# Values times film weights once, context times that per batch, and row statistics a turn ahead, in the selective attention stage of a one-core kernel

**Trace summary.** One profiled execution on the slowest core, in us unless ns is written; L12 is line 12 of the kernel. 1 busy time (PEld: TensorE's weight loads), 2 busy tenths in 40 slices (PEclk: granted clock), 3 DMA queues, 4 the chain that ended last, 5 costly groups with the idle time before them and its releaser, 6 DMA issues. The chain is left out here.

```text
span 4436.7 us, 70562 instructions
## 1 busy us (share of the span) xinstructions
PE 4068.3 (92%) x23248; PEld 3212.8 (72%) x23248; DVE 3231.7 (73%) x7695; ACT 2273.5 (51%) x5395; POOL 575.3 (13%) x1096
## 2 busy tenths in 40 slices
PE   6997997999789999999999999999999679999788
PEld 5886775777567787787777777777787457667565
DVE  6995666766757777777777777777776588888457
ACT  3554664555346556555655556556564134444244
POOL 1331001010320000000000000000023323333111
PEclk9998998999889999999999999999999589999999
DMA  3001000000000000000000000000001100000011
GB/s 97 0 0 38 0 0 1 0 0 0 15 7 1 2 4 2 5 1 5 1 2 5 2 5 1 2 5 2 2 1 44 33 1 1 0 0 0 5 37 39
DMA packets 34246, 40.38 MB, mean 9 GB/s; under 512 B 6270, under 2 KB 30470, under 8 KB 33930
## 3 DMA queue, kind: packets, MB, share of 16 engines
q1 hardware_dynamic: 33196, 36.90, 2.8%
q10 hardware_dynamic: 800, 0.33, 0.0%
HBM read 32.76 MB, written 4.19 MB: 8 GB/s over the span
## 5 line engine op out<-in xcount | busy, mean ns | idle before, releaser
L1724 ACT ACTIVATE global_prob_t_high<-psum 128x512 fp32r<-128x512 f32 x960 | 569.7, 600 | 590.1 <-PE psum L1838 590.1
L1632 DVE TENSOR_TENSOR global_prob_t_low<-psum,global_prob_t_high 128x512 fp32r<-128x512 f32 x960 | 657.0, 690 | 250.5 <-ACT global_prob_t_high L1724 236.6
L1638 DVE TENSOR_REDUCE global_top<-psum 128x1 f32<-128x480 f32 x1024 | 666.7, 658 | 111.9 <-PE psum L1798 106.6
L1796 PE MATMUL psum<-global_prob_t_high,global_v_low 128*128 128x512 f32 x960 | 455.8, 475 | 0.8
L1796 PE MATMUL psum<-global_k_high,global_q_low 128*128 128x480 f32 x1024 | 391.1, 382 | 16.9 <-ACT spare L1745 14.5
L1798 PE MATMUL psum<-global_k_high,global_q_high 128*128 128x480 f32 x1024 | 391.7, 383 | 0.0
L1797 PE MATMUL psum<-global_k_low,global_q_high 128*128 128x480 f32 x1024 | 389.2, 380 | 0.0
L1797 PE MATMUL psum<-global_prob_t_low,global_v_high 128*128 128x512 f32 x960 | 379.6, 395 | 0.0
L1798 PE MATMUL psum<-global_prob_t_high,global_v_high 128*128 128x512 f32 x960 | 379.3, 395 | 0.0
L1745 ACT ACTIVATE spare<-psum,global_bias 128x480 f32<-128x480 f32 x512 | 337.1, 663 | 16.6 <-DVE global_bias L1641 15.1
L1745 ACT ACTIVATE global_prob<-psum,global_bias 128x480 f32<-128x480 f32 x512 | 337.0, 661 | 1.4
(11 more groups left out here) (470 smaller groups left out, 8471.0 us busy)
## 6 DMA issues: line engine op xcount, KB each, us to landing
x_res<-in_x SPq DMA_DIRECT2D x8, 512.0 KB, 9.9
moe_we<-in_expert_t SPq DMA_DIRECT2D x8, 512.0 KB, 7.6
out<-x_res SPq DMA_DIRECT2D x16, 256.0 KB, 2.1
cho_wqkv<-in_L_ffn_Wqkv SPq DMA_DIRECT2D x2, 1536.0 KB
self_ctx_t<-in_ctx_t SPq DMA_DIRECT2D x2, 1440.0 KB, 13.9
sel_w<-in_L_xattn_W SPq DMA_DIRECT2D x2, 1024.0 KB, 11.0
global_ctx_t<-in_ctx_t SPq DMA_DIRECT2D x1, 1440.0 KB
sel_ctx_t<-in_ctx_t SPq DMA_DIRECT2D x1, 1440.0 KB
```

Of the source, the lines that this page charges most:

```text
L1632: dve.tensor_tensor(dst, psum, high.bitcast(F32), ALU.subtract).then_inc(ready.sem, 1)
L1638: ins = dve.tensor_reduce(top[:, c:c + 1], w.psum[:, c, 0:chunk], AX.X, ALU.max)
L1724: act.activation(dst, psum, ACT.Copy).then_inc(ready.sem, 1)
L1796: pe.matmul(to, lhs_low, rhs_high, start=start, stop=False)
```

**Starting point.**

| what | value |
|---|---|
| median of 3 runs | 4438.66 us (4436.61 to 4439.12) |
| the profiled execution | 4439.32 us, span 4436.7 us |
| busy in the whole span | PE 4068.3 us (92%), DVE 3231.7 us (73%), ACT 2273.5 us (51%), POOL 575.3 us (13%) |

**Task.**

```python
Q = (x_text @ Wq).reshape(Bb, Tt, H, DH)
K = (x_vision @ Wk).reshape(Bb, Gg, H, DH)
scores = jnp.einsum('bthd,bghd->bhtg', Q, K) / np.sqrt(DH).astype(np.float32)
...
topv, topi = jax.lax.top_k(scores, K_TOP)
probs = jax.nn.softmax(topv, axis=-1)
...
attn_mean = attn.mean(axis=1)
V = x_vision @ Wv
c_t = jnp.einsum('btg,bgd->btd', attn_mean, V)
c_t = c_t * text_mask[..., None]
x = layernorm(x_text, g_norm_in, b_norm_in)
scale_in, shift_in = jnp.split(c_t @ W_film_in + b_film_in, 2, axis=-1)
x = x * (1.0 + mod_gate * scale_in) + mod_gate * shift_in
y = s4d(x, log_dt, A_re, A_im, C_re, C_im, D_skip)
scale_out, shift_out = jnp.split(c_t @ W_film_out + b_film_out, 2, axis=-1)
y = y * (1.0 + mod_gate * scale_out) + mod_gate * shift_out
xt = x_text + y
h = layernorm(xt, g_ffn, b_ffn)
h = jax.nn.gelu(h @ W1 + b1, approximate=False) @ W2 + b2
xt = xt + h
return layernorm(xt, g_norm_out, b_norm_out)
```

**Modification.** Before the first batch's choice is over, TensorE turns Wv, multiplies it by both film matrices and keeps the product (`v_film`). For each batch it multiplies the context by `v_film` in two halves (`ctx_film`), and the films come from the averages times `ctx_film`; a row of ones under the averages meets a row of film biases under `ctx_film`. Values, `c_t` and their copies are gone, and the film matrices are loaded when the stage starts, into room that the hidden layer uses later. Row statistics of a batch (M) are taken one turn before its scores, which adds a turn to the pipeline; ScalarE normalises at the head of its turn, and VectorE's output product for `done` goes behind the base rows of T.

```diff
-    v = [sb(f"v{n}", [NCTX, D]) for n in range(2)]
+    wv_t = sb("wv_t", [P, DK, 2, CP])
+    v_film = sb("v_film", [CP, 2, 4 * D])
+    ctx_film = [sb(f"ctx_film{n}", [NCTX + 1, 4 * D]) for n in range(2)]
...
-    mean_t = sb("mean_t", [NCTX, LANES, P])
-    c_t = sb("c_t", [P, DK, LANES, P])
+    mean_t = sb("mean_t", [NCTX + 1, LANES, P])
...
+        for n in range(-3, 2):
+            iteration((n + 3, (n + 3) % 2), (n + 2, n % 2) if n >= -2 else None, (n + 1, (n + 1) % 2) if n >= -1 else None,
+                      (n, n % 2) if n >= 0 else None, n - 1 if n >= 1 else None)
...
+        @block.sync
+        def _(sp):
+            io = w.io
+            for n, end in enumerate(("in", "out")):
+                sp.dma_start(film[:, n, :, :], io[f"L3_xattn_W_film_{end}"].rearrange("(k p) n -> p k n", p=P)
+                             ).then_inc(film_loaded.sem, 16)
+                for p in range(2):
+                    sp.dma_start(ctx_film[p][NCTX:NCTX + 1, FILM_AT[f"film_{end}"]],
+                                 io[f"L3_xattn_b_film_{end}"].partition_broadcast(1)).then_inc(film_loaded.sem, 16)
+            for s in range(LANES):
+                sp.dma_start(mean_t[NCTX:NCTX + 1, s, :], io["upto"][0:1, :]).then_inc(film_loaded.sem, 16)
+
...
                 if done is not None:
                     scale_rows(pool, chain, "b", 2 * done + 1)
-                if T:
-                    scale_rows(pool, chain, "a", T[0])
-                    scale_normed_rows(pool, chain)
+                if M:
+                    i, p = M
+                    need(pool, "xl_ready", i - 1)
+                    scale_rows(pool, chain, "a", i)
+                    need(pool, "u_base", i - 2)
+                    scale_normed_rows(pool, chain, p)
...
-                if T:
-                    stats("a", T[0], x_tile(T[0]))
-                if done is not None:
-                    need(dve, "yn_ready", done)
-                    link(dve.tensor_tensor(y, y, rows["g_norm_out"][:, :].unsqueeze(1).to_broadcast([P, LANES, D]),
-                                           ALU.mult))
-                    need(dve, "x_biased", done)
-                    dve.tensor_tensor(both_tiles(done), both_tiles(done), y, ALU.add).then_inc(sig("x_updated").sem, 1)
+                if M:
+                    i, p = M
+                    need(dve, "rstd_normed", i - 1)
+                    stats("a", i, x_tile(i))
...
+                if done is not None:
+                    need(dve, "yn_ready", done)
+                    link(dve.tensor_tensor(y, y, rows["g_norm_out"][:, :].unsqueeze(1).to_broadcast([P, LANES, D]),
+                                           ALU.mult))
+                    need(dve, "x_biased", done)
+                    dve.tensor_tensor(both_tiles(done), both_tiles(done), y, ALU.add).then_inc(sig("x_updated").sem, 1)
...
+            def keep_ctx_film(i, p, n):
+                need(act, "ctx_film_psum", 2 * i + n)
+                act.activation(ctx_film[p][0:NCTX, n * 2 * D:(n + 1) * 2 * D], w.psum[0:NCTX, 4 + n, :],
+                               ACT.Copy).then_inc(sig("ctx_film_ready").sem, 1)
...
                 if T:
                     i, p = T
+                    need(act, "rstd_a", i)
+                    need(act, "base_ready", i - 2)
+                    normalise("a", lambda s: w.x_res[:, i * LANES + s, :], xl[p]).then_inc(sig("xl_ready").sem, 1)
                     need(act, "kv_ready", i)
-                    act.activation(k_t[:, :], w.psum[:, 0, 0:NCTX], ACT.Copy)
-                    act.activation(v[p][:, :], w.psum[0:NCTX, 0, P:P + D], ACT.Copy).then_inc(sig("kv_copied").sem, 1)
+                    act.activation(k_t[:, :], w.psum[:, 0, 0:NCTX], ACT.Copy).then_inc(sig("kv_copied").sem, 1)
                 if F:
                     i, p = F
...
-                if F:
-                    i, p = F
-                    need(act, "c_psum", i)
-                    act.activation(c_t[:, :, :, :], w.psum[:, 3, :].rearrange("p (k l t) -> p k l t", k=DK, t=P),
-                                   ACT.Copy).then_inc(sig("c_ready").sem, 1)
...
-                if now:
-                    i, p = now
-                    need(act, "rstd_b", 2 * i)
-                    normalise("b", lambda s: xt[:, s, :], h).then_inc(sig("h_ready").sem, 1)
-                    need(act, "h_t_psum", i)
-                    act.activation(h_t, w.psum[:, 7, :].rearrange("p (k l t) -> p k l t", k=DK, t=P),
-                                   ACT.Copy).then_inc(sig("h_t_ready").sem, 1)
+                if T and isinstance(T[0], int) and T[0] == 0:
+                    keep_v_film()
...
+                if now:
+                    i, p = now
+                    need(act, "rstd_b", 2 * i)
+                    normalise("b", lambda s: xt[:, s, :], h).then_inc(sig("h_ready").sem, 1)
+                if T:
+                    keep_ctx_film(T[0], T[1], 0)
+                if now:
+                    i, p = now
+                    need(act, "h_t_psum", i)
+                    act.activation(h_t, w.psum[:, 7, :].rearrange("p (k l t) -> p k l t", k=DK, t=P),
+                                   ACT.Copy).then_inc(sig("h_t_ready").sem, 1)
+                if T:
+                    keep_ctx_film(T[0], T[1], 1)
...
-            def films(i, n, name):
+            def films(i, p, name):
                 for s in range(LANES):
-                    bank = w.psum[:, 2 + s, :]
-                    pe.matmul(bank, ones_r[:, :], row_parts[:, ROW_AT[name]], start=True, stop=False)
-                    for k in range(DK):
-                        last = pe.matmul(bank, c_t[:, k, s, :], film[n][:, k, :], start=False, stop=(k == DK - 1))
+                    last = pe.matmul(w.psum[:, 2 + s, :], mean_t[:, s, :], ctx_film[p][:, FILM_AT[name]],
+                                     start=True, stop=True)
                 last.then_inc(sig(f"{name}_psum").sem, 1)
...
+            def values_by_film():
+                pe.wait_ge(film_loaded.sem, all_film_loaded)
+                for c in range(DK):
+                    for k in range(2):
+                        at = (c * 2 + k) * CP
+                        last = pe.transpose(w.psum[:, 6, at:at + CP], wv[:, k, c * P:(c + 1) * P], w.ident[0:CP, 0:CP])
+                last.then_inc(v_psum.sem, 1)
+                pe.wait_ge(v_ready.sem, v_ready.count(0))
+                for n in range(2):
+                    for k in range(2):
+                        for c in range(DK):
+                            last = pe.matmul(w.psum[0:CP, 4 + 2 * n + k, :], wv_t[:, c, k, :], film[:, n, c, :],
+                                             start=(c == 0), stop=(c == DK - 1))
+                        last.then_inc(v_psum.sem, 1)
+                pe.wait_ge(v_ready.sem, v_ready.count(4))
+
+            def ctx_by_film(i, n):
+                for k in range(2):
+                    last = pe.matmul(w.psum[0:NCTX, 4 + n, :], ctx_b[:, k, :], v_film[:, k, n * 2 * D:(n + 1) * 2 * D],
+                                     start=(k == 0), stop=(k == 1))
+                last.then_inc(sig("ctx_film_psum").sem, 1)
...
+                if F:
+                    need(pe, "mean_t_ready", F[0])
...
-                if F:
-                    i, p = F
-                    need(pe, "mean_t_ready", i)
-                    for k in range(DK):
-                        last = pe.matmul(w.psum[:, 3, k * LANES * P:(k + 1) * LANES * P],
-                                         v[p][:, k * P:(k + 1) * P], mean_t[:, :, :], start=True, stop=True)
-                    last.then_inc(sig("c_psum").sem, 1)
...
                 if F:
                     i, p = F
-                    if isinstance(i, int) and i == 0:
-                        pe.wait_ge(rows_ready.sem, rows_ready.count(0))
-                    need(pe, "c_ready", i)
-                    films(i, 0, "film_in")
+                    need(pe, "film_out_ready", i - 1)
+                    need(pe, "ctx_film_ready", 2 * i + 1)
+                    films(i, p, "film_in")
+                if T and isinstance(T[0], int) and T[0] == 0:
+                    values_by_film()
+                if T:
+                    ctx_by_film(T[0], 0)
...
+                if T:
+                    ctx_by_film(T[0], 1)
...
                     for c in range(4):
+                        if T and c < 2:
+                            need(pe, "ctx_film_ready", 2 * T[0] + c)
...
-                    films(i, 1, "film_out")
...
-                        pe.matmul(w.psum[:, 4 + s, 0:D], ones_r[:, :], row_parts[:, ROW_AT["b2"]],
-                                  start=True, stop=False)
+                        pe.matmul(w.psum[:, 4 + s, 0:D], ones_r[:, :], row_parts[:, :], start=True, stop=False)
```

(101 more changed lines are left out.)

**Outcome.** Change in run time: -1.2%.

The change takes the kernel from 4437.64 to 4382.75 us (medians of four runs each; ratio 0.9876, 95% interval 0.9859 to 0.9893): 54.9 us faster, where 33 us were forecast, and below the forecast's range (4390 to 4428 us). In the profiled executions the span falls from 4436.7 to 4377.6 us.

The account below looks back on a forecast made before the run. VectorE was taken to set the 38.7 us turn, so only its idle time could be won. 30 us from turns, minus 3 at the start, plus 6 in the last turns made 33 us: 4406 us, between 4390 and 4428.

Parts of the forecast that it names:

- 2.0 us a turn from waits: Middle of the selective stage: the change takes only VectorE's idle time, 2.0 us a turn over 15 turns, 30 us.
- 1.47 us for the normalised rows: Steady turn: VectorE's wait ahead of the output norm's product goes, with statistics a turn ahead and the product moved; 1.47 us.
- some 0.5 us of small waits: Steady turn: VectorE's small waits go as well, some 0.5 us.
- the 0.97 us ahead of the inverse transform: Steady turn: this VectorE wait shrinks or stays, since VectorE and TensorE both get there earlier; 0.97 us before.
- shorter film products: Film products behind the top-k: half as many passes per film, eight more a batch for context times film; worth nothing.
- The first exponentials: Stage start: they wait behind 24 half-clock TensorE passes, about 23 us against some 14 us of room; about 9 us late.
- Copying the context after the measuring: First turn: its context is copied only after the measuring, costing 3 us.
- waits of 3.09 and 4.02 us: Second turn: both waits are lost in return for the late start, 3.09 and 4.02 us.
- Last turns: End of the stage, chains without a top-k: they lose film passes and a copy, some 6 us gained.
- the shorter bias rows: Offset against the costs at the start: shorter bias rows save about 2 us.

**Why the prediction was too small.**

**Main cause of the measured time.** The new order of work does most of it: row statistics taken a turn ahead, ScalarE's normalising at the head of its turn, and the output product moved behind the base rows. Put into the old kernel alone it took 36.4 us off (39.6 us in the stage's trace). VectorE no longer stands behind ScalarE's normalised rows (27.4 us of waits in the stage fell to 2.7) and the inverse transform (23.0 to 4.6).

The forecast had this mechanism: 2.0 us a turn from waits, measured 2.15. That the size came out is partly luck. The forecast added 1.47 us for the normalised rows and some 0.5 us of small waits, and counted the 0.97 us ahead of the inverse transform at nothing. In a steady turn the 1.47 and the 0.97 us went, and small waits of 0.2 to 0.7 us stayed.

**Step that failed: shorter film products "worth nothing while VectorE leads".** They end the film earlier, so GpSimd's base add (the film's shift added to the normalised rows) starts earlier: 1.12 us ahead of a VectorE product of two SBUF inputs in a steady turn, in place of 0.20 us. That add had been holding the product up. The product lasted 2.08 us in the steady turns and 1.16 us once the add was out of its way; 11.0 us in the stage, which the forecast did not have. Moving only that add in the old kernel took 8.5 us off; the new films with the old order gave 6.4 us. The root of the miss was taking 33.77 us of busy time in a turn for work: 0.92 us of it was waiting for GpSimd.

The Trainium skill bears on this: "SBUF — State Buffer", section "SBUF: two separate sides", says that VectorE, in an instruction with two SBUF inputs, and GpSimd, in one that reads SBUF, share a pair of ports as an exclusive lock, which whoever starts first holds for its whole instruction. The trace agrees in both directions: 1.16 to 2.08 us for VectorE when the add began first, 1.27 to 2.18 us for the add when VectorE did.

**Start: mechanism right, size wrong.** The first exponentials were to come 9 us late, behind 24 passes at half clock in 23 us; VectorE waited 2.07 us for them. TensorE's granted clock was 0.50 (1.2 GHz) when the new products began and 0.99 (2.4 GHz) from 3531 to 3545 us, while the old kernel had 0.50 up to 3555 us: the 24 passes took 13.4 us (9.70 and 3.69). Copying the context after the measuring was to cost 3 us: VectorE had the first maximum 18.5 us into the stage before, 22.7 us with the new order alone and 20.8 us after the change. The 2 us between the last two are the first batch's product of context and values (1.91 us), which the change takes out of that chain. The second turn was to lose waits of 3.09 and 4.02 us; the first went, the second fell to 2.82 us.

**Last turns: size nearly right, cause wrong.** Forecast 6 us from film passes and a copy, measured 8.4. But the new order put into the old kernel gave 9.3 us there, and the new films with the old order none. In the last turns VectorE before stood 2.69 us for normalised rows and 4.24 us for the inverse transform; the order takes the first away in all but the last turn and cuts the second to 1.2 us.

**The sum.** By the forecast's terms, the fifteen turns between the first and the last batch's maximum were to give 30 us: 30 from waits, with the 9 us lost at the start won back by the second turn and the shorter bias rows. They gave 42.9. The base add, moved alone, gave 8.7 us in that part, and the start won some 4.7 us there in place of nothing (2.07 us lost, 4.3 and 2.4 won back), together about what the forecast lacked. The stage as a whole fell by 49.0 us. The medians differ by 54.9, and the 5.9 us between the two stay unexplained.

**What is left.** With the new order and the base add moved, but the old film maths, the kernel took 4392.75 us beside 4385.71 us for the changed one. These 7.0 us are for the new products and loads, together with the add's other place. The values product at the start (2.0 us) and the shorter bias rows (2.4 us: three VectorE instructions, 3.41 to 0.96 us) are part of it; the rest wasn't taken apart. And of the 59.1 us between the profiled executions, 10.3 lie ahead of the stage. Scatter of nearly that size is seen without any change: the stage of the changed kernel began at 3508.7 us in one profile and at 3516.9 in another, 8.2 us apart.

**What to carry to other kernels.**

When an engine sets the turn, compare the durations of one instruction over the whole stage before taking its busy time for work: here a shortest of 1.16 and a median of 2.08 us was a wait in disguise, and what ran beside it on GpSimd named the cause. Work off the path still sets when another engine's instruction falls, so a change there can be worth time by moving a collision: 0.92 us a turn here. A cheaper test than new maths is moving the colliding instruction behind an event that already exists, which gave 8.5 us in the old kernel.

**What was not expected of the hardware.**

- VectorE and GpSimd lengthened each other only in some pairs: the base add beside the product of two SBUF inputs cost 0.9 us, while the replacing of maxima beside the same add kept its 0.27 us.
- GpSimd's context copy lasts 0.38 us alone and 1.31 to 1.35 us beside the same product when VectorE began first. In the steady turn of the changed kernel this costs nothing, since TensorE reads the copy 3 us after its end.
- TensorE's granted clock went from 0.50 to 0.99 at about 3531 us, in the middle of the new kernel's run of sixteen 512-column passes. It was back at 0.50 from 3545 us on, after 32 one-column passes in 3.6 us and with TensorE idle from 3544.0 to 3548.3 us.
